# A lookup, interaction and MLP kernel on eight cores: sixteen GpSimd memsets between gathers taken out

## The chip, the cores and the metric

The kernel runs on the 8 cores of one Trainium2 chip. Each core takes 256 of the 2048 samples and works alone; nothing is exchanged. The time of a run is the time in device microseconds of the slowest core.

## What is computed

For each sample, 26 rows of 64 numbers are looked up, one in each of 26 tables (a gather). From there on the reference is, cut to what matters:

```python
x = layer_norm(dense_t @ Wd.T, gd, bd)                       # 128 numbers of a sample
y = layer_norm(einsum('bnd,ed->bne', rows, Ws), gs, bs)      # 26 x 128
y = layer_norm(einsum('bne,pn->bep', y, Wsi), gsi, bsi)      # 128 x 32
T = concatenate([x[:, None, :], swapaxes(y, 1, 2)], axis=1)  # 33 x 128
Z = einsum('bnd,bmd->bnm', T, T)                             # lower triangle: 528 numbers
z = layer_norm(Zflat @ Wl.T, gl, bl) * mask                  # 384 of 512 live
h = relu(concatenate([z, dense_t], 1) @ W_top1 + b_top1)
y = relu(h @ W_top2 + b_top2) @ W_top3
```

All of it is float32. `setup_inputs` also draws the biases and gains, so none of them can be left out.

## The kernel before, in words

**Gathers.** All tables lie in one table in HBM. A core has 256 x 26 rows to fetch. They are cut into 26 tiles of 128 rows, in two streams (two halves of each unit's samples), so there are 52 gathers, each of 128 rows of 256 bytes. GpSimd issues them one by one with an indirect DMA (L331). The tiles are grouped in ten **chunks**; a chunk has its own semaphore `s_landed[c]`. With two gathers to a tile, the chunks hold, in order, 4, 4, 6, 6, 6, 8, 6, 6, 4 and 2 gathers. They are called chunks 0 to 9 here.

**The spacer.** After every gather but those of chunk 0, GpSimd fills a buffer `spacer` of 128x512 with zeros (L338). Nothing reads this buffer. Before each of these memsets GpSimd waits for the one before it by `s_space`, which it set itself. There are 48 of them. GpSimd does nothing else after its first microseconds.

**Work on a chunk.** TensorE transposes a chunk's tiles once it has landed (L350, `transpose_rows`), ScalarE copies them from PSUM (`rowsT`, L651), TensorE multiplies them with a Gram matrix (L360, `row_gram`), VectorE makes a variance for each row from the product and the rows (L938 to L943), ScalarE the reciprocal root (L657), and VectorE scales the rows (L949).

**Work on a unit.** The 256 samples are also cut in eight units of 32 (16 of each stream). For each unit TensorE mixes the scaled rows (L377, `sum_features`), ScalarE copies the result (`usb`, L663), TensorE projects each stream's half (L392, `project`), ScalarE squares (L676), VectorE sums (L957), ScalarE takes the reciprocal root (L683), VectorE normalises (`tx`, L963, `normalise`), TensorE makes the products of a sample's columns (L403), and ScalarE stages them (`zst`, L687). After every second unit VectorE merges the two triangles (L975), and VectorE and ScalarE place them for the next matmul (`zs`, L988 and L699, eight copies each of 32x80, "place_slots"); then TensorE multiplies with `wl` (L423), and the layers on top follow behind the last units.

**Order.** Every engine's program is written out by hand, in one fixed order; an engine that waits holds all that is behind it. Before chunk 0 TensorE has a step over the weights `wl` (L515, `fold_bsi`), which waits for that load. ScalarE then rewrites `wl` before it copies chunk 0. SyncE issues the load of `wl` (1280 KB) once chunk 0 has landed, that of `w1` (1280 KB) once chunk 2 has, and that of `w2` (512 KB) once chunk 3 has. VectorE makes three products for `mix` (L1073, two inputs in SBUF; they cover 3, 4 and 6 tiles, in this order) while GpSimd gathers chunks 1 and 2.

The function that the diff touches:

Of the kernel before, what the change touches and what calls it, by code (L numbers as in the profile page):

```python
# [49 lines left out]
CHUNKS, UNIT_CHUNKS = [], []  # L50
# [53 lines left out]
def build(nc, A, out):  # L104
    with ExitStack() as ctx:
# [6 lines left out]

        ids_sb = sb("ids_sb", [P, 2, STREAMS * TILES], I32)
        packs = {n: sb(n, [P, sum(w for _, w in cols)]) for n, cols in PACKS.items()}
        view = {}
        for n, cols in PACKS.items():
# [170 lines left out]
        def need(eng, s, n):  # L287

            if n > 0:
                eng.wait_ge(s, n)  # L290
# [6 lines left out]
        @blk.sync  # L297
        def _(sp):
            sp.dma_start(ids_sb[:], A["ids"]).then_inc(s_ids, 16)
            sp.dma_start(packs["dense_pack"][:], A["dense_pack"]).then_inc(s_dense, 16)  # L300

            def behind(c):
                sp.wait_ge(s_landed[c], 16 * STREAMS * (CHUNKS[c][1] - CHUNKS[c][0]))

            behind(0)
            sp.dma_start(wl[:].rearrange("p n c -> p (n c)"), A["wl"].rearrange("p n c -> p (n c)")).then_inc(s_wlin, 16)
            sp.dma_start(lower[:], A["lower"]).then_inc(s_wlin, 16)
            behind(2)
            sp.dma_start(w1[:].rearrange("p n c -> p (n c)"), A["w1"].rearrange("p n c -> p (n c)")).then_inc(s_w1, 16)
            behind(3)  # L310
            sp.dma_start(w2[:].rearrange("p n c -> p (n c)"), A["w2"].rearrange("p n c -> p (n c)")).then_inc(s_top, 16)
            sp.dma_start(b1_rows[:], A["b1_rows"]).then_inc(s_b1, 16)
            sp.wait_ge(s_y, len(GROUPS))
            sp.dma_start(out, y[:]).then_inc(s_out, 16)
            sp.wait_ge(s_out, 16)


        @blk.gpsimd
        def _(pool):

            for h in range(STREAMS):
                pool.memset(usb[h][D:], 0.0)
            pool.memset(wcg[D:], 0.0).then_inc(s_zero, 1)
            spaces = 0
            pool.wait_ge(s_zero, 1)
            pool.wait_ge(s_idx, 1)
            for c, (lo, hi) in enumerate(CHUNKS):
                for t in range(lo, hi):
                    for h in range(STREAMS):
                        n = t * STREAMS + h  # L330
                        pool.indirect_dma_start(  # L331
                            rows[:, t, h, :], None, A["table"],
                            bass.IndirectOffsetOnAxis(ap=idx[:, n:n + 1], axis=0),
                        ).then_inc(s_landed[c], 16)
                        if c > 0:
                            need(pool, s_space, spaces)
                            spaces += 1
                            pool.memset(spacer[:], 0.0).then_inc(s_space, 1)  # L338
            for c, (lo, hi) in enumerate(CHUNKS):
                pool.wait_ge(s_landed[c], 16 * STREAMS * (hi - lo))  # L340
# [909 lines left out]
```

## Time and profile before

| what | value |
|---|---|
| median of 3 runs | 132.16 us (131.06 to 132.82) |
| profiled execution | 132.41 us |
| span of its slowest core (core 6) | 130.5 us |
| spans of all cores | 128.5 to 130.5 us |
| TensorE busy | 92.8 us (71%) |
| VectorE busy | 68.1 us (52%) |
| ScalarE busy | 60.3 us (46%) |
| GpSimd busy | 77.9 us (60%) |

The span goes from a core's first to its last instruction. What lies around it is 132.41 - 130.5 = 1.9 us. Busy shares are averages over the whole span; the start, the stretch in which gathers arrive, and the end have different limits, so they are read apart.

### The profile page before, as it was taken

To read this page: it belongs to the slowest core of one execution; us is meant where nothing else is said; L and a number is where in the kernel's file an instruction comes from. 1 tells how busy PE (TensorE), PEld (TensorE's weight loads), DVE (VectorE), ACT (ScalarE), POOL (GpSimd) and SP (SyncE) were. 2 spreads that over 40 slices of the span, in tenths; PEclk is the share of its full clock that TensorE was granted. 3 is DMA by queue.
4 is the path that set the end of the run, shared out by engine and by line. 5 is a ranking of instruction groups with operands and counts; after the bars stand their busy time and mean duration, and the time that the engine had idled before them with its cause. 6 is when DMAs were issued, how large, how long until landed. Compare 5 with 4: busy or idle time off the path is not lost.

```text
span 130.5 us, 2634 instructions; the slowest of 8 cores (128.5 to 130.5 us)
## 1 busy us (share of the span) xinstructions
PE 92.8 (71%) x995; PEld 57.5 (44%) x995; DVE 68.1 (52%) x176; ACT 60.3 (46%) x157; POOL 77.9 (60%) x107
## 2 busy tenths in 40 slices
PE   0036238950456999887965894797699999997993
PEld 0025102210345655643543643515356756756991
DVE  0499768220152466785996056992667896220000
ACT  3100330029411365747692424862659557845233
POOL 4278898888888888888888888888000000000000
PEclk9999999999555589999999869959999999999999
DMA  3921571115815111110110101001000000000000
GB/s 83 202 84 20 170 277 20 20 20 151 290 23 180 25 20 25 23 25 20 20 25 19 21 18 24 18 18 23 10 0 5 0 5 5 0 0 0 5 0 0
DMA packets 2983, 6.18 MB, mean 47 GB/s; under 512 B 1237, under 2 KB 1494, under 8 KB 2714
## 3 DMA queue, kind: packets, MB, share of 16 engines
q1 hardware_dynamic: 874, 3.61, 8.2%
q0 software_dynamic: 1664, 1.71, 6.7%
q10 hardware_dynamic: 432, 0.69, 2.2%
q8 instruction: 8, 0.13, 0.4%
q14 instruction: 5, 0.04, 0.1%
HBM read 6.01 MB, written 0.00 MB: 46 GB/s over the span
## 4 chain that ended last, share of the span: by engine, by line
POOL 58%; PE 24%; issue 8%; DMA 6%; ACT 3%; DVE 0%; POOLq 0%
POOL rows L331 38%; POOL spacer L338 19%; PE p_c L392 3%; DMA rows<-table_in,idx 3%; DMA ids_sb<-ids_in 3%; PE p_q L452 2%; PE p_c L452 2%; PE p_rt L423 2%; PE p_z L403 2%; ACT zT L728 2%; PE p_m L423 2%; PE p_q L473 2%; PE p_c L473 2%; PE p_z L482 1%; PE p_m L482 1%
## 5 line engine op out<-in xcount | busy, mean ns | idle before, releaser
L331 POOL DMA_INDIRECT rows<-table_in,idx x52 | 50.6, 974 | 12.7 <-issue 9.0
L338 POOL MEMSET spacer<- 128x512 f32 x48 | 26.1, 543 | 0.1
L392 PE MATMUL p_c<-usb,wcg 128*128 128x512 f32 x32 | 20.3, 753 | 0.0
L360 PE MATMUL p_q<-gram,rowsT 128*128 128x128 f32 x52 | 10.7, 350 | 8.1 <-ACT rowsT L651 8.1
L938 DVE TENSOR_TENSOR prod<-p_q,rows 128x384 f32<-128x384 f32 (+3 forms) x10 | 5.0, 503 | 18.4 <-PE p_q L360 13.6
L963 DVE TENSOR_TENSOR tx<-p_c,crstd 128x512 f32<-128x512 f32 x16 | 10.7, 687 | 7.1 <-ACT crstd L683 7.0
L676 ACT ACTIVATE csq<-p_c 128x512 f32<-128x512 f32 x16 | 9.5, 597 | 10.2 <-PE p_c L392 9.9
L360 PEld LDWEIGHTS p_q<-gram,rowsT 128*128 128x128 f32 x52 | 8.5, 239 | 10.9 <-issue 7.2
L957 DVE TENSOR_REDUCE cvar<-csq 128x16 f32<-128x512 f32 x16 | 10.9, 682 | 3.4 <-ACT csq L676 3.2
L377 PE MATMUL p_u<-mix,rows_n 128*64 128x192 f32 (+4 forms) x128 | 11.0, 319 | 2.2 <-DVE rows_n L949 1.7
L699 ACT ACTIVATE zs<-zst 32x80 f32<-32x80 f32 (+1 forms) x32 | 10.7, 335 | 1.8 <-DVE zst L975 1.4
L663 ACT ACTIVATE usb<-p_u 64x512 f32<-64x512 f32 x16 | 9.4, 589 | 3.7 <-PE p_u L377 2.9
L377 PEld LDWEIGHTS p_u<-mix,rows_n 128*64 128x64 f32 x128 | 8.5, 147 | 5.6 <-DVE rows_n L949 2.7
L350 PE MATMUL p_rt<-rows_pack,rows 128*128 128x128 f32 x26 | 5.5, 316 | 7.2 <-DMA rows<-table_in,idx 7.2
L988 DVE COPY zs<-zst 32x80 f32<-32x80 f32 (+1 forms) x32 | 9.8, 307 | 0.5
L515 PE MATMUL p_m<-wl,fold_w 128*64 128x512 f32 x10 | 7.5, 923 | 2.5 <-DMA lower<-lower_in 2.5
L392 PEld LDWEIGHTS p_c<-usb,wcg 128*128 128x128 f32 x32 | 6.6, 239 | 4.8 <-issue 3.4
L403 PEld LDWEIGHTS p_z<-tx 128*32 128x32 f32 x512 | 5.5, 110 | 7.3 <-issue 5.4
L350 PEld LDWEIGHTS p_rt<-rows_pack,rows 128*128 128x128 f32 x26 | 3.4, 160 | 11.0 <-DMA rows<-table_in,idx 9.4
L403 PE MATMUL p_z<-tx 128*32 128x34 f32 x512 | 7.2, 198 | 1.0 <-DVE tx L963 0.6
L651 ACT ACTIVATE rowsT<-p_rt 128x384 f32<-128x384 f32 (+3 forms) x10 | 4.4, 443 | 5.2 <-PE p_rt L350 5.1
L423 PE MATMUL p_m<-wl,zs 128*64 128x256 f32 x40 | 5.6, 392 | 1.0 <-issue 1.0
(133 smaller groups left out, 124.7 us busy)
## 6 DMA issues: line engine op xcount, KB each, us to landing
wl<-wl_in SPq DMA_DIRECT2D x1, 1280.0 KB, 7.0
w<-w_in SPq DMA_DIRECT2D x1, 1280.0 KB
rows<-table_in,idx POOLq DMA_INDIRECT x52, 2.7
w<-w_in SPq DMA_DIRECT2D x1, 512.0 KB
dense_pack<-dense_pack_in SPq DMA_DIRECT2D x1, 384.0 KB
rows_pack<-rows_pack_in ACTq DMA_DIRECT2D x1, 256.0 KB, 3.5
mix_pack<-mix_pack_in ACTq DMA_DIRECT2D x1, 247.0 KB
small_pack<-small_pack_in ACTq DMA_DIRECT2D x1, 172.5 KB
```

Of the source, the lines that this page charges most:

```text
L331: pool.indirect_dma_start(rows[:, t, h, :], None, A["table"], bass.IndirectOffsetOnAxis(ap=idx[:, n:n + 1], axis=0),).then_inc(s_landed[c] ...
L338: pool.memset(spacer[:], 0.0).then_inc(s_space, 1)
L360: last = pe.matmul(p_q[:, n * P:(n + 1) * P], rowsT[:, n * P:(n + 1) * P], gram[:].rearrange("p a d -> p (a d)"), start=True, stop=True)
L377: last = pe.matmul(p_u[D * h:D * h + D, (a - US * k) * PROJ:(b + 1 - US * k) * PROJ], rows_n[:, t, h, :], mix[:, t % PERIOD, a - s0:b + 1 ...
L392: pe.matmul(p_c[h][:], wcg[:], usb[h][:], start=True, stop=True).then_inc(s_c_in, 1)
L403: last = pe.matmul(p_z[k % 2][PROJ * b:PROJ * b + PROJ, g * TW:(g + 1) * TW], sample[:, 0:PROJ], sample, start=True, stop=True)
L423: last = pe.matmul(out_bank[n][BS * j:BS * j + BS, 0:CW], zs[:, m, n * BS:(n + 1) * BS], wl[:, m, j * CW:(j + 1) * CW], start=(m == 0), st ...
L676: act.activation(csq[h][:], p_c[h][:].rearrange("p (a b) -> p a b", b=PROJ), ACT.Square, scale=float(PROJ) ** -0.5).then_inc(s_csq, 1)
L699: last = act.activation(dst[PROJ * j:PROJ * j + PROJ, 0:w, b, :], src[:, PLACE * j:PLACE * j + w, :], ACT.Copy)
L957: dve.tensor_reduce(cvar[h][:], csq[h][:], AX.X, ALU.add).then_inc(s_cvar, 1)
L963: dve.tensor_tensor(tx[k % 2][:, US * h:US * h + US, 0:PROJ], p_c[h][:].rearrange("p (s c) -> p s c", c=PROJ), crstd[h][:].unsqueeze(2).to ...
L988: last = dve.tensor_copy(dst[PROJ * j:PROJ * j + PROJ, 0:w, b, :], src[:, PLACE * j:PLACE * j + w, :])
```

## The change

The memset is now issued only in chunks 3 to 7. Chunks 1, 2, 8 and 9 lose it (4 + 6 + 4 + 2 = 16 memsets, with the wait before each); chunk 0 had none. The gathers, their order and all semaphores that other engines wait for stay as they are, and so do the programs of the four other engines.

```diff
                             bass.IndirectOffsetOnAxis(ap=idx[:, n:n + 1], axis=0),
                         ).then_inc(s_landed[c], 16)
-                        if c > 0:
+                        if 2 < c < len(CHUNKS) - 2:
                             need(pool, s_space, spaces)
                             spaces += 1
                             pool.memset(spacer[:], 0.0).then_inc(s_space, 1)
```

On GpSimd, at the start of the gathers, there stands before (`rows` is the destination of a gather):

```order
L331 DMA rows<-table_in,idx 128x64 x5
L338 MEMSET spacer 128x512
L331 DMA rows<-table_in,idx 128x64
L338 MEMSET spacer 128x512
L331 DMA rows<-table_in,idx 128x64
```

and now:

```order
L331 DMA rows<-table_in,idx 128x64 x15
L338 MEMSET spacer 128x512
L331 DMA rows<-table_in,idx 128x64
L338 MEMSET spacer 128x512
L331 DMA rows<-table_in,idx 128x64
```

Where five gathers stood in a row (chunk 0 and the first of chunk 1), there are now fifteen (up to the first of chunk 3).

On GpSimd, at the end of the gathers, there stands now:

```order
L331 DMA rows<-table_in,idx 128x64
L338 MEMSET spacer 128x512
L331 DMA rows<-table_in,idx 128x64
L338 MEMSET spacer 128x512
L331 DMA rows<-table_in,idx 128x64 x6
```

Before, the six last gathers (chunks 8 and 9) had a memset behind each, the very last one included.

## Rows read from the trace of the kernel before

**Rows 1.** The page, part 4: the chain that ended last, shares of the span.
```profile
POOL 58%; PE 24%; issue 8%; DMA 6%; ACT 3%; DVE 0%; POOLq 0%
```

**Rows 2.** The view of all cores: span, mean granted TensorE clock.
```profile
core 5: 129.8 us, clock 0.921
core 6: 130.5 us, clock 0.922
```

**Rows 3.** Timeline of GpSimd, core 6: start us, us, engine, line, operation, [idle before <-releaser].
```profile
6.94 0.94 POOL L331 DMA_INDIRECT rows<-table_in,idx  x1 [0.30 <-issue]
8.19 0.94 POOL L331 DMA_INDIRECT rows<-table_in,idx  x1 [0.30 <-issue]
...
17.78 1.43 POOL L331 DMA_INDIRECT rows<-table_in,idx  x1 [0.16 <-issue]
...
88.06 0.95 POOL L331 DMA_INDIRECT rows<-table_in,idx  x1 [0.17 <-issue]
89.01 0.54 POOL L338 MEMSET spacer<- 128x512 f32 x1
89.72 0.95 POOL L331 DMA_INDIRECT rows<-table_in,idx  x1 [0.17 <-issue]
```

**Rows 4.** The chain of waits, core 6: start us, us, what.
```profile
89.72 3.68 DMA rows<-table_in,idx
```

**Rows 5.** Timeline of TensorE, core 6: transposes of chunks 0 and 5 to 9.
```profile
27.61 0.44 PE L350 MATMUL p_rt<-rows_pack,rows 128*128 128x128 f32 x2
...
62.23 0.66 PE L350 MATMUL p_rt<-rows_pack,rows 128*128 128x128 f32 x4 [0.72 <-DMA rows<-table_in,idx]
...
72.41 0.55 PE L350 MATMUL p_rt<-rows_pack,rows 128*128 128x128 f32 x3 [2.09 <-DMA rows<-table_in,idx]
...
82.23 0.55 PE L350 MATMUL p_rt<-rows_pack,rows 128*128 128x128 f32 x3 [2.02 <-DMA rows<-table_in,idx]
...
88.99 0.44 PE L350 MATMUL p_rt<-rows_pack,rows 128*128 128x128 f32 x2 [1.13 <-DMA rows<-table_in,idx]
...
93.44 0.33 PE L350 MATMUL p_rt<-rows_pack,rows 128*128 128x128 f32 x1 [1.22 <-DMA rows<-table_in,idx]
```

**Rows 6.** Busy time by stretch, core 6: us, PE, PEld, DVE, ACT, POOL, PEclk, DMA, GB/s.
```profile
95.00:120.00 25.00, 24.47 (x312) 16.05 (x310) 14.13 (x49) 16.27 (x46) 0.00 (x0) 1.00 0.01 2
```

**Rows 7.** Timeline of TensorE, core 5, chunks 6 to 9.
```profile
74.01 0.94 PE L360 MATMUL p_q<-gram,rowsT 128*128 128x128 f32 x6
...
78.71 1.25 PE L377 MATMUL p_u<-mix,rows_n 128*64 128x128 f32 x16 [1.65 <-DVE rows_n L949]
82.30 0.55 PE L350 MATMUL p_rt<-rows_pack,rows 128*128 128x128 f32 x3 [2.34 <-DMA rows<-table_in,idx]
...
83.43 1.65 PE L360 MATMUL p_q<-gram,rowsT 128*128 128x128 f32 x6 [0.19 <-ACT rowsT L651]
84.87 2.74 PE L392 MATMUL p_c<-usb,wcg 128*128 128x512 f32 x4
88.96 0.44 PE L350 MATMUL p_rt<-rows_pack,rows 128*128 128x128 f32 x2 [1.35 <-DMA rows<-table_in,idx]
...
92.58 0.33 PE L350 MATMUL p_rt<-rows_pack,rows 128*128 128x128 f32 x1 [0.39 <-DMA rows<-table_in,idx]
```

**Rows 8.** Timeline of ScalarE, core 5, beside chunk 7.
```profile
80.02 1.38 ACT L699 ACTIVATE zs<-zst 32x80 f32<-32x80 f32 x4 [0.88 <-DVE zst L975]
```

**Rows 9.** Timeline of VectorE, core 5, beside chunk 7.
```profile
80.45 3.07 DVE L988 COPY zs<-zst 32x80 f32<-32x80 f32 x8
83.75 0.69 DVE L963 TENSOR_TENSOR tx<-p_c,crstd 128x512 f32<-128x512 f32 x1 [0.22 <-ACT crstd L683]
```

**Rows 10.** Timeline of VectorE, core 6: mix products, copies with GpSimd idle.
```profile
15.50 2.88 DVE L1073 TENSOR_TENSOR mix<-wsic,mix_pack 128x576 f32<-128x576 f32 x3
...
99.33 0.96 DVE L988 COPY zs<-zst 32x80 f32<-32x80 f32 x4
```

**Rows 11.** Timeline of GpSimd, core 5: its longest gather.
```profile
17.16 2.13 POOL L331 DMA_INDIRECT rows<-table_in,idx  x1 [0.17 <-issue]
```

## The prediction

> **What bounds the kernel now.** I read the chain that ended last first. GpSimd has 58% of it [rows 1]: from the first gather to the last one the chain is one gather after another with the memset between, and it leaves GpSimd only at 89.72 us, when the last gather is issued. So I looked for what spaces the gathers. In the timeline of GpSimd a gather takes 0.95 us, a memset 0.54 and the issue gap 0.17, and the next gather starts 89.72 - 88.06 = 1.66 us after the one before. In chunk 0, which has no memset, the step is 8.19 - 6.94 = 1.25 us: 0.94 and a gap of 0.30 [rows 3]. Then the timeline of TensorE, for who waits for the gathers. On core 6 the transposes of chunks 5 to 9 each wait for rows: 0.72, 2.09, 2.02, 1.13 and 1.22 us. Chunk 0, whose four gathers are issued by about 11 us (8.19 and two more steps), is transposed only at 27.61 us, behind the step over `wl`, and up to chunk 4 TensorE never waits for rows: it is working off arrears [rows 5]. After the last chunk the gathers are over and TensorE is dense: 24.47 of the 25 us from 95 on are busy, at full granted clock [rows 6]. So three stretches: to about 61 us the engines bound, from 61 to 93 us the gathers, then TensorE.
>
> **The step that is removed.** A removed memset brings the next gather forward by 1.66 - 1.25 = 0.41 us: the gap grows from 0.17 to 0.30, so less than the 0.54 of the memset is won. Ten are gone before chunk 3, so all gathers of chunks 3 to 7 are issued 10 x 0.41 = 4.1 us earlier. Of the last six, five stand before a gather; the one behind the last gather is worth nothing. The last gather starts 15 x 0.41 = 6.15 us earlier. The bounds of the duration of an unspaced gather are 0.94 us (chunk 0) and 2.13 us (the longest gather, on core 5) [rows 3, 11]; I take 0.94, since the four rows without a memset lie nearest, and correct for the cause of the long ones.
>
> **What holds a gather.** The gather of 17.78 us on core 6 took 1.43, 0.48 more than usual [rows 3]; VectorE ran its three mix products from 15.50 to 18.38 [rows 10]. The last, the longest, ends at 18.38, 0.6 after that gather began. Core 5's 2.13 has 1.18 of such holding [rows 11]. In the changed kernel core 6's gather falls some 1.6 us earlier, about 16.2, and the next starts about 17.4, just when the long product runs, so it is held about 1.0 in place of 0.48. I book 0.5 us of loss: chunks 5 to 7 land 3.6 us earlier, chunk 9 lands 5.6 us earlier. On core 5 the hold can hardly grow. The Trainium skill (SBUF, section "Who interferes with whom") says that a VectorE instruction with two SBUF inputs contends with a GpSimd instruction that reads SBUF; the rows agree, 1.43 and 2.13 against 0.95.
>
> **Core 6, chunk by chunk.** Chunk 6 could be transposed at 72.41 - 2.09 = 70.32 and lands at 68.8: TensorE takes it at once. Chunk 7 lands at 82.23 - 3.6 = 78.6; TensorE would be ready at 80.21 less what it won until then. If the 2.09 us at chunk 6 carry through, that is 78.1, so it starts as it lands, at 78.6. Chunk 8 lands at 88.99 - 3.6 - 4 x 0.41 = 83.75, with TensorE ready at 87.86 - 3.6 = 84.26: so -4.7. Chunk 9 lands at 93.44 - 5.6 = 87.84, TensorE ready at 92.22 - 4.7 = 87.5: it starts at 87.84, 5.6 us earlier. Behind it all is dense, so core 6 ends at 130.5 - 5.6 = 124.9 us. The last gather needs 3.68 us to land, which stays [rows 4].
>
> **Core 5, where the engines take over.** Core 5 has a span of 129.8 us [rows 2] but waits for rows only at chunks 7, 8 and 9: 2.34, 1.35 and 0.39 us [rows 7]. TensorE is through with the mixing at 78.71 + 1.25 = 79.96, so chunk 7 starts there, 2.34 earlier, whatever the gathers do. What the wait covered comes up next:
> - ScalarE places slots from 80.02 to 81.40 [rows 8] before it can copy chunk 7, so its Gram product starts 1.5 us earlier, at 81.9, not 2.3.
> - VectorE places slots until 80.45 + 3.07 = 83.52; only then comes the normalising that stood at 83.75 [rows 9], and the second half's projection needs it: 83.52 + 0.69 = 84.2, and a projection of about 1.0 brings TensorE to 85.2. Before, it was done with these at 84.87 + 2.74 = 87.61 [rows 7], so 2.4 us earlier. Part of that is TensorE itself: the six Gram matmuls took 1.65 us at chunk 7, right behind the wait, and 0.94 at chunk 6, behind none [rows 7].
> - Chunk 8 (landed by 83.9) starts at 85.2, 3.8 us earlier, and chunk 9 some 4.0 earlier, the sum of 2.34, 1.35 and 0.39 being 4.08.
>
> Core 5 ends at 129.8 - 4.0 = 125.8 us and is then the slowest core. With the 1.9 us around the span: 127.7 us. The profiled execution (132.41) is 0.25 above the median of the runs (132.16); I forecast **127.6 us** as the median, 3.5% less.
>
> **What costs nothing.** The load of `w1` starts some 3.6 us earlier, since chunk 2 lands earlier; it meets nothing but gathers. The load of `wl` waits for chunk 0, which is unchanged, but now shares the engines with one or two more gathers of 32 KB; if it lands 0.3 us later, all arrears grow by 0.3 and core 5 ends at 126.1. The six other cores have waits between these two.
>
> **Rivals.**
> 1. *The gathers stay the bound on all cores.* Then core 6 is slowest with 124.9 + 1.9 = 126.8, or 126.3 if the extra hold of 0.5 does not come. For it: without waits more steps may run as fast as chunk 6's Gram product, which gives core 5 more than I count. Against: core 5's rows. Chance 0.20.
> 2. *VectorE and ScalarE take the gain.* At chunk 7 core 5's normalising can move by 0.2 us only [rows 9]. If this sets the pace and only the waits at chunks 8 and 9 are won, the gain is 0.2 + 1.35 + 0.39 = 1.9 and the time 129.8 - 1.9 + 1.9 = 129.8; with a later `wl`, 130.1. Against: chunk 7's normalising is needed only by the second projection. Chance 0.15.
> 3. *VectorE's copies hold the gathers of chunk 8.* These four now run beside the eight copies. The nearest row is 3.07 us for eight, 0.38 each, against 0.96 for four, 0.24 each, with GpSimd idle [rows 9, 10]: it was the copies that got longer, and no gather beside them. If each of four gathers is held one copy, chunk 9 lands 1.5 us later than I say: core 6 ends at 126.4, the time is 128.3. The Trainium skill (SBUF, section "SBUF: two separate sides") has this rule, that copies of VectorE from SBUF to SBUF lock GpSimd out of writing descriptors. It speaks for a smaller gain, and the rows do not bear it out here. Chance 0.05.
> 4. *Slower: unspaced gathers stall.* Only four in a row are shown unspaced; fifteen might pile up while `wl`'s 1280 KB are on the same DMA engines (13 to 20 us), and GpSimd would wait for room. Place: the gathers of chunks 1, 2, 8 and 9. Price: if each takes 2.13 us, as in the row of core 5, the last one starts 15 x (2.13 + 0.30 - 1.66) = 11.6 us later, and the time is 144. It decides from a mean of 1.66 - 0.30 = 1.36 us per unspaced gather on; above that the change loses. For it: both long rows lie in that stretch. Against: the mix products account for both. Chance 0.06.
>
> That the change does nothing at all is out: the order shows 16 memsets fewer.
>
> **How the numbers follow.** Forecast 127.6 with 0.54 (its own range 126.9 to 128.9), rivals 0.20, 0.15, 0.05 and 0.06. A measurement of this kernel can tell about 2% from no change, 129.5 us and 134.8 us. Below 129.5: the forecast, rival 1, rival 3, and a small part of rival 2: 0.54 + 0.20 + 0.05 + 0.02 = 0.81, rounded down to 0.80. Within 2%: most of rival 2 and the mild end of rival 4, 0.15. Slower: 0.05. The range reaches from 126.0 (rival 1 with its hold gone) to 129.9 (rival 2), which leaves out rival 4 and the edges.
>
> **What would show it.** Unspaced gathers in steps of 1.25 us and 0.95 long; the first gather of chunk 3 3.6 to 4.5 us earlier, the last one about 5.6; one gather near 17 us held by the mix products. On TensorE no wait for rows at chunks 5 and 6, short ones at 7 to 9 on cores like 6, none or nearly none on cores like 5; the span's end as much earlier as chunk 9's transpose. I am wrong if unspaced gathers are longer than 1.3 us, if chunk 9's transpose comes less than 3 us earlier on the slowest core, or if a load lands later and moves chunk 0.

## The result

The changed kernel takes 135.82 us (median of 4 runs, 135.09 to 136.2), the kernel before, on the same chip, 132.27 us (4 runs, 131.06 to 132.82). The ratio is 1.026, with a 95% interval of 1.017 to 1.036: slower, where 127.6 us were forecast. In some runs below one die is slower than the other at a lower granted clock, which can't be told from a disturbance of the chip by the times alone; where most runs of a kernel are so, no ratio is given, and the time is the median of all its runs. The profiled execution took 135.91 us. The view of all cores of the changed kernel (span, mean granted TensorE clock) shows that this is not one story but two:

```profile
core 0: 123.8 us, clock 0.931
core 1: 124.2 us, clock 0.918
core 2: 124.2 us, clock 0.918
core 3: 124.5 us, clock 0.918
core 4: 129.3 us, clock 0.908
core 5: 134.1 us, clock 0.911
core 6: 126.5 us, clock 0.919
core 7: 129.6 us, clock 0.921
```

Cores 0 to 3, one die, end at 123.8 to 124.5 us. That is what was forecast, and a little more. Cores 4 to 7, the other die, end at 126.5 to 134.1, though they run the same program. The page (of core 5) has in part 4, the chain that ended last, and in part 5, the costliest groups (busy us, mean ns of one, idle before):

```profile
PE 57%; issue 23%; ACT 7%; DVE 6%; another core or an unknown queue 5%; ACTq 1%
...
L331 POOL DMA_INDIRECT rows<-table_in,idx x52 | 51.0, 982 | 13.9 <-issue 10.2
```

GpSimd led the chain before with 58% [rows 1]; now it is no longer in the line of shares. "Issue", time in which an engine waits for nothing that the profile shows, went from 8% to 23%, and a new entry, "another core or an unknown queue", has 5%. No cores exchange anything in this kernel, so that name alone is a sign. The mean gather is 982 ns long: the gathers did not stall.

**An undisturbed core.** The timeline of GpSimd on core 0 (start us, duration us, then what the engine sat idle for and who released it):

```profile
15.63 1.19 POOL L331 DMA_INDIRECT rows<-table_in,idx  x1 [0.30 <-issue]
17.12 1.83 POOL L331 DMA_INDIRECT rows<-table_in,idx  x1 [0.30 <-issue]
...
77.24 0.97 POOL L331 DMA_INDIRECT rows<-table_in,idx  x1 [0.17 <-issue]
78.52 0.94 POOL L331 DMA_INDIRECT rows<-table_in,idx  x1 [0.30 <-issue]
79.77 0.94 POOL L331 DMA_INDIRECT rows<-table_in,idx  x1 [0.30 <-issue]
```

An unspaced gather is 0.94 long and its step 79.77 - 78.52 = 1.25 us, as in chunk 0 before [rows 3]. Two gathers near 17 us are held: 1.19 and 1.83. TensorE's transposes of chunks 7 and 9 on the same core, and below them that of chunk 9 on this core before the change:

```profile
78.03 0.55 PE L350 MATMUL p_rt<-rows_pack,rows 128*128 128x128 f32 x3 [3.38 <-DMA rows<-table_in,idx]
...
86.70 0.33 PE L350 MATMUL p_rt<-rows_pack,rows 128*128 128x128 f32 x1
```

```profile
91.42 0.33 PE L350 MATMUL p_rt<-rows_pack,rows 128*128 128x128 f32 x1 [0.26 <-DMA rows<-table_in,idx]
```

One wait for rows is left on core 0, 3.38 us at chunk 7; chunks 5, 6, 8 and 9 have none. (Cores 1 to 3 wait 2.61 to 3.68 us at chunk 7 and also 1.40 to 1.94 us at chunk 6, core 2 0.40 us at chunk 5; none waits at chunks 8 and 9.) Chunk 9 is transposed at 86.70, against 91.42 before.

**A disturbed core.** Core 5: the timelines of TensorE (`sum_features` of one unit, then the transposes of chunks 7, 8 and 9), of ScalarE and of GpSimd.

```profile
80.27 0.90 PE L377 MATMUL p_u<-mix,rows_n 128*64 128x128 f32 x8 [1.48 <-DVE rows_n L949]
81.58 0.56 PE L377 MATMUL p_u<-mix,rows_n 128*64 128x192 f32 x4 [0.41 <-issue]
83.06 0.48 PE L377 MATMUL p_u<-mix,rows_n 128*64 128x96 f32 x3 [0.92 <-issue]
85.27 0.32 PE L377 MATMUL p_u<-mix,rows_n 128*64 128x96 f32 x1 [1.73 <-issue]
85.52 0.90 PE L350 MATMUL p_rt<-rows_pack,rows 128*128 128x128 f32 x3
...
93.85 0.38 PE L350 MATMUL p_rt<-rows_pack,rows 128*128 128x128 f32 x2
...
96.96 0.33 PE L350 MATMUL p_rt<-rows_pack,rows 128*128 128x128 f32 x1
```

```profile
86.17 0.26 ACT L669 ACTIVATE tx<-xT 128x32 f32<-128x32 f32 x1 [6.18 <-remote]
```

```profile
83.18 0.94 POOL L331 DMA_INDIRECT rows<-table_in,idx  x1 [0.27 <-issue]
```

ScalarE copies `xT` into `tx` only at 86.17, after 6.18 idle us whose end is put down to "remote": the profile saw no engine of this core give the signal in that time. The copy waits for a signal of TensorE (`s_z_in`), given behind matmuls that ended at 78.78, so it comes 7.4 us late. TensorE itself goes on until 81.17, then stutters: three more pieces with 0.41, 0.92 and 1.73 us of "issue" before them, in a series that took 1.25 us in one go before [rows 7]. The chain of waits of core 5 (start us, duration us, what) and its busy time by stretch (us; PE, PEld, DVE, ACT, POOL; clock; DMA share; GB/s):

```profile
79.41 0.58 ACT csq L676
79.99 6.16 another core or an unknown queue
```

```profile
80.00:90.00 10.00, 4.07 (x52) 2.49 (x53) 3.48 (x13) 2.87 (x10) 3.31 (x4) 0.64 0.09 16
```

In the ten us from 80 on TensorE is busy for 4.07 us, VectorE for 3.48, ScalarE for 2.87, and the granted clock of TensorE falls to 0.64 (at the kernel before it was busy 6.16 there, at 0.83). GpSimd's last gather starts at 83.18, and 2.99 us later everything moves again. On core 6 the same can be read with one signal alone: TensorE's Gram product, then VectorE's product `prod`, which waits for `s_q_in`, the Gram product's signal, and for nothing else.

```profile
78.85 1.65 PE L360 MATMUL p_q<-gram,rowsT 128*128 128x128 f32 x6
80.29 3.22 PE L392 MATMUL p_c<-usb,wcg 128*128 128x512 f32 x4
```

```profile
85.13 0.56 DVE L938 TENSOR_TENSOR prod<-p_q,rows 128x384 f32<-128x384 f32 x1 [5.28 <-remote]
```

The Gram product begins at 78.85 and has 1.65 us of work, so it ends at 80.5; TensorE has by then gone on to its next matmuls (80.29). VectorE, idle for 5.28 us, takes it up at 85.13, 4.6 us after its end and 2.3 us after the last gather's start (82.81). On cores 4 and 7 VectorE is idle for 5.45 and 5.90 us before the same product. I call this a **hold**: TensorE has gone on to its next work, and its signal reaches VectorE and ScalarE late. The number in a bracket is the whole idle time of the waiting engine; how late the signal is, is counted from the end of TensorE's work.

**It was there before, small.** The kernel before, core 5, ScalarE and then TensorE:

```profile
54.54 0.26 ACT L669 ACTIVATE tx<-xT 128x32 f32<-128x32 f32 x1 [2.03 <-remote]
...
65.31 0.60 ACT L651 ACTIVATE rowsT<-p_rt 128x512 f32<-128x512 f32 x1 [1.06 <-remote]
```

```profile
65.96 1.16 PE L360 MATMUL p_q<-gram,rowsT 128*128 128x128 f32 x8 [1.35 <-issue]
```

The same two names, "remote" and "issue", for 1.1 to 2.0 us. Core 7 had such waits too (1.92 and 1.91 us the longest); behind 28 us the six other cores had no wait on "remote" of 0.5 us or more.

### The profile page after: what moved, and what is told of

The parts are those of the page before. It is cut to its first block, busy times and chain, and to the rows that moved or that the text cites. A ratio compares the mean times of both kernels' runs of the same rounds, so it can differ in the third digit from the quotient of the medians.

```text
span 134.1 us, 2618 instructions; the slowest of 8 cores (123.8 to 134.1 us)
## 1 busy us (share of the span) xinstructions
PE 92.5 (69%) x995; PEld 58.3 (43%) x995; DVE 66.5 (50%) x176; ACT 59.9 (45%) x157; POOL 69.6 (52%) x91
## 2 busy tenths in 40 slices
DMA packets 2983, 6.18 MB, mean 46 GB/s; under 512 B 1237, under 2 KB 1494, under 8 KB 2714
## 4 chain that ended last, share of the span: by engine, by line
PE 57%; issue 23%; ACT 7%; DVE 6%; another core or an unknown queue 5%; ACTq 1%
PE p_q L360 9%; PE p_c L392 8%; PE p_u L377 7%; PE p_m L515 6%; PE p_m L423 4%; PE p_z L403 4%; PE p_q L452 2%; PE p_rt L350 2%; PE p_c L452 2%; PE p_rt L423 2%; ACT zT L728 2%; PE p_c L473 1%; PE p_q L473 1%; PE p_z L482 1%
## 5 line engine op out<-in xcount | busy, mean ns | idle before, releaser
L392 PE MATMUL p_c<-usb,wcg 128*128 128x512 f32 x32 | 18.0, 674 | 0.5 <-issue 0.5
L338 POOL MEMSET spacer<- 128x512 f32 x32 | 17.3, 541 | 0.1
L377 PE MATMUL p_u<-mix,rows_n 128*64 128x192 f32 (+4 forms) x128 | 12.0, 324 | 7.5 <-issue 4.8
L403 PEld LDWEIGHTS p_z<-tx 128*32 128x32 f32 x512 | 6.1, 113 | 9.9 <-issue 7.0
L403 PE MATMUL p_z<-tx 128*32 128x34 f32 x512 | 8.1, 202 | 3.3 <-issue 2.0
L988 DVE COPY zs<-zst 32x80 f32<-32x80 f32 (+1 forms) x32 | 8.4, 262 | 0.5
L949 DVE TENSOR_TENSOR rows_n<-rows,rrstd 128x384 f32<-128x384 f32 (+3 forms) x10 | 5.0, 500 | 2.8 <-ACT rrstd L657 2.0
L669 ACT ACTIVATE tx<-xT 128x32 f32<-128x32 f32 x8 | 2.0, 261 | 9.6 <-remote 9.5
(133 smaller groups left out, 125.9 us busy)
```

The costliest lines, as they stand in the source:

```text
L377: last = pe.matmul(p_u[D * h:D * h + D, (a - US * k) * PROJ:(b + 1 - US * k) * PROJ], rows_n[:, t, h, :], mix[:, t % PERIOD, a - s0:b + 1 ...
L392: pe.matmul(p_c[h][:], wcg[:], usb[h][:], start=True, stop=True).then_inc(s_c_in, 1)
L403: last = pe.matmul(p_z[k % 2][PROJ * b:PROJ * b + PROJ, g * TW:(g + 1) * TW], sample[:, 0:PROJ], sample, start=True, stop=True)
```

## The experiments

Three theories stood against each other at the start. **A**: gathers issued densely by GpSimd delay the signals that TensorE gives, on one of the two dies. **B**: arrears do it; TensorE, which hardly waits for rows any more, gives its signals faster than they are passed on, whatever the gathers do at the end. **C**: an accident of the chip or the run. The later expectations split A (is it the pause, the pace, the rows or the gather instructions) and ask after other DMA traffic; each says what its letters mean. Every kernel was run beside the kernel before on its chip, whose medians were 131.57 to 132.27 us.

### The two halves of the change, all of it, and the change again

```diff
-                        if c > 0:
+                        if c > 2:                        # e1_front: chunks 1, 2 lose it
+                        if 0 < c < len(CHUNKS) - 2:      # e2_back: chunks 8, 9 lose it
+                        if c < 0:                        # e3_none: all lose it
+                        if 2 < c < len(CHUNKS) - 2:      # e4_again: the change
```

> Only the ten memsets of chunks 1 and 2 are gone; chunks 8 and 9 keep theirs. The changed kernel lost its time on cores 4 to 7, where from about 80 to 86 us VectorE and ScalarE waited 3.6 to 6.2 us for signals that TensorE should have given long before. Theory A (the six unspaced gathers at the end hold up TensorE's signals on cores 4 to 7): no such wait here, last gather 15 - 5 = 10 steps of 0.41 us earlier, all cores near 126.5 us, time about 128. Theory B (arrears: TensorE, which no longer waits for rows, issues its small matmuls faster than its signals are passed on, whatever the gathers do at the end): the wait of 5 to 6 us stays, cores 4 to 7 at 128 to 134, time about 134. Theory C (chance of the chip): no repetition of any sort, 128.

> Only the six memsets of chunks 8 and 9 are gone; chunks 1 and 2 keep theirs. Theory A: the late wait of about 5 us stands on cores 4 to 7, at the last six gathers, now at about 83 to 90 us, and the time is 133 to 137, slower than before; cores 0 to 3 end 2 us earlier than before (5 x 0.41), near 127. Theory B: arrears are as in the kernel before until chunk 7, so little of the late wait, all cores near 128.5, time about 130.4.

> No memset behind any gather. Gathers in steps of 1.25 us throughout, the last one about 47 x 0.41 - 0.5 = 18.8 us earlier than before. Theory A: signals are held on cores 4 to 7 all the time that gathers run, from 13 to about 72 us, most of all in the dense stretch from 45 us on; these cores at 135 us or more, cores 0 to 3 bound by the engines at perhaps 118. Theory B: the same picture on cores 4 to 7 (nothing waits for rows any more, arrears are largest), but the waits spread to where the small matmuls stand, also after the last gather, 75 to 100 us.

> The changed kernel itself once more, beside the others on one chip. Theories A and B: again 135 to 136 us, with cores 4 to 7 at 127 to 134 and cores 0 to 3 near 124. Theory C (chance of the chip that ran it first): another picture, all cores near 124.5 to 126, time about 127.6.

Before on this chip: 132.06 us. **e1_front** took 130.96, 127.77, 131.28 and 131.38 us (median 131.12). Seven cores of the profiled execution end at 124.9 to 126.2, core 3 at 129.2, and core 3 is the one with holds, of VectorE for one:

```profile
62.40 0.69 DVE L963 TENSOR_TENSOR tx<-p_c,crstd 128x512 f32<-128x512 f32 x1 [2.46 <-remote]
```

In the one run of 127.77 us core 3 ends at 125.9 like the rest: this is what the ten memsets are worth where no hold comes, 3.2%. **e2_back** took 135.49 us, ratio 1.029 (1.022 to 1.035): the six memsets at the end, alone, lose about all that the change loses. Two of its cores, one of each die (the disturbed die is die 0 on this chip):

```profile
core 3: 133.1 us, clock 0.872
core 4: 127.4 us, clock 0.905
```

On cores 0 to 3 VectorE is idle for 5.4 to 5.8 us before it takes up a Gram product, until 89.8 to 90.3, again 2.4 to 3.1 us after the last gather's start (86.95 to 87.56). **e4_again** took 136.71, 136.36, 132.31 and 136.78 us: the loss is no accident of the first measurement, though once it stayed away. **e3_none** took 161.17 us, 29 us more than before. Its dies:

```profile
die 0 (median of its cores): 157.5 us, clock 0.828
die 1 (median of its cores): 118.5 us, clock 0.942
```

Die 1, without any memset, ends at 118.5 us, 10 us ahead of the first core of the kernel before (128.5 to 130.5). Die 0, with the same program, ends at 157.5. Core 3 of e3_none, busy time by stretch, and below it core 4 in the first of these stretches:

```profile
60.00:70.00 10.00, 0.36 (x2) 0.06 (x1) 0.00 (x0) 0.00 (x0) 7.84 (x9) 0.50 0.15 27
70.00:80.00 10.00, 0.00 (x0) 0.00 (x0) 0.00 (x0) 0.00 (x0) 0.04 (x1) 0.50 0.02 3
```

```profile
60.00:70.00 10.00, 8.98 (x123) 5.59 (x122) 6.99 (x16) 7.04 (x20) 7.56 (x9) 1.00 0.14 26
```

From 70 to 80 us nothing works on core 3 at all, and its last gather was issued at 69.10. The last pieces before the silence and the first behind it, of TensorE, ScalarE and VectorE:

```profile
58.71 1.65 PE L360 MATMUL p_q<-gram,rowsT 128*128 128x128 f32 x6 [5.88 <-issue]
```

```profile
58.17 0.49 ACT L651 ACTIVATE rowsT<-p_rt 128x384 f32<-128x384 f32 x1 [8.14 <-issue]
```

```profile
81.58 0.56 DVE L938 TENSOR_TENSOR prod<-p_q,rows 128x384 f32<-128x384 f32 x1 [31.10 <-remote]
```

ScalarE finished copying `rowsT` at 58.66 and TensorE took it at 58.71: a signal from ScalarE to TensorE takes its usual time. TensorE's answer, due at 60.36, reaches VectorE at 81.58, 21 us late. So the hold has a direction, and it lasts beyond the last gather, here by 12.5 us. The low clock is a consequence: it stands at 0.50 while TensorE has nothing to do. Theory C is out, since the loss came back on a second chip. So is theory B as it was stated: e1_front keeps the arrears and has no late hold of 5 us on any core, e2_back has it on four, and the other die works off the same arrears without a hold. Both halves play a part, the last one most.

### How dense is too dense

```diff
-                            pool.memset(spacer[:], 0.0).then_inc(s_space, 1)
+                            pool.memset(spacer[:, 0:128], 0.0).then_inc(s_space, 1)   # f1_short
+                            pool.memset(spacer[:, 0:256], 0.0).then_inc(s_space, 1)   # f2_half
-                        if c > 0:
+                        if c > 3:                                                     # g1_front3
```

> A memset of a quarter of the width (128x128) behind every gather but chunk 0's, so GpSimd pauses after each gather, but the step falls only to about 0.95 + 0.17 + 0.2 = 1.32 us. The run without any memset held TensorE's signals on one die for up to 41 us (spans 156 to 159 us there, 118 to 120 on the other). Theory A1 (the pause itself, or the engine change behind a gather, frees the signals): no hold, both dies near 118 to 120, time about 121. Theory A2 (the pace of gathers counts): still far above what is drained at a step of 1.66; the disturbed die at 145 to 157 us, the other at 118 to 120.

> The same with a memset of half the width (128x256), step about 1.43 us. Theory A1: no hold, time about 123. Theory A2: the hold grows with the pace, so between the quarter width and the kernel before: the disturbed die at 135 to 148 us, the other about 121.

> No memset in chunks 1, 2 and 3; all others keep theirs, at the end too. The run with only the first ten gone showed no late hold, spans of 125 to 126 us on both dies but for one core at 129.2. If unspaced gathers do no harm before about 35 us, while TensorE sends few signals: last gather another 6 x 0.41 = 2.5 us earlier, most cores at 123.5 to 125, bounded by the engines, the worst at 127 to 129, time 127 to 130.5. If the row of 20 fills something up that the spaced gathers can't drain: holds of 2 us and more on one die between 35 and 66 us, time 131 to 136.

Before on this chip: 131.57 us. With the whole memset the step is 1.66 us. **f2_half** has 1.44 us (on its core 3 one gather at 64.65, the next at 66.09) and took 155.67 us; **f1_short** has 1.34 and took 160.14. The undisturbed die's median spans are 120.0 and 118.8, the disturbed one's 149.2 and 156.0. A step of 1.44 all along already brings most of the loss of e3_none: whatever spacing is needed lies close to the 1.66 of the kernel before. f1_short showed one thing more. Its GpSimd waits before each memset for the signal of its own memset before. On core 1:

```profile
69.58 0.20 POOL L338 MEMSET spacer<- 128x128 f32 x1 [0.16 <-POOL spacer L338]
69.94 0.95 POOL L331 DMA_INDIRECT rows<-table_in,idx  x1 [0.15 <-issue]
71.75 0.20 POOL L338 MEMSET spacer<- 128x128 f32 x1 [0.86 <-remote]
```

The first of these memsets ends at 69.78, and the next, which waits for nothing but that signal and the gather (over at 70.89), starts at 71.75: GpSimd's own signal took 1.97 us to come back to it. Sixteen waits of GpSimd for its own signal (0.15 to 1.24 us) stand in the traces of three cores of the disturbed die between 25 and 95 us, none on the other die. TensorE's signals are not the only ones that come late, then; they are those that come latest.

**g1_front3** leaves 21 gathers in a row unspaced in place of 15 and spaces all the rest. It took 144.84 us. VectorE on its core 3, and TensorE's Gram product for the first of these lines:

```profile
37.59 0.42 DVE L938 TENSOR_TENSOR prod<-p_q,rows 128x256 f32<-128x256 f32 x1 [11.27 <-remote]
...
48.52 0.42 DVE L938 TENSOR_TENSOR prod<-p_q,rows 128x256 f32<-128x256 f32 x1 [9.08 <-remote]
```

```profile
31.95 1.20 PE L360 MATMUL p_q<-gram,rowsT 128*128 128x128 f32 x4 [6.18 <-issue]
```

Most of the first idle time stands there in the kernel before too (6.88 us on its core 5), but the Gram product ends at 33.15 and is taken up at 37.59, 4.4 us late. This first hold comes right behind the last unspaced gather, which starts at 31.18 on this core; more follow, and the one that ends at 61.22, with 10.92 us idle and 6.8 of them behind the end of the Gram product, comes when the gathers have long been 1.66 apart. Fifteen in a row (e1_front) cost one core 3.3 us (129.2 against 125.9 in the run without a hold); 21 cost core 3 some 20 us against the other die (143.0 against 122.3 to 123.2), and the kernel 13 us against the kernel before. That reads as if something fills up and empties slowly at a step of 1.66.

### A pause in between, and rows against instructions

```diff
+                if c == len(CHUNKS) - 2:                                              # f4_pause, on the change
+                    pool.wait_ge(s_landed[c - 1], 16 * STREAMS * (CHUNKS[c - 1][1] - CHUNKS[c - 1][0]))

-                            rows[:, t, h, :], None, A["table"],
-                            bass.IndirectOffsetOnAxis(ap=idx[:, n:n + 1], axis=0),
+                            rows[0:64, t, h, :], None, A["table"],                     # h1_halfrows, i1_half_none
+                            bass.IndirectOffsetOnAxis(ap=idx[0:64, n:n + 1], axis=0),
-                        if c > 0:
+                        if c < 0:                                                     # i1_half_none only

+            for i in range(24):                                                       # h2_plain, SyncE
+                sp.dma_start(extra[:], A["table"][P * i:P * i + P, :]).then_inc(s_extra, 16)
+                sp.wait_ge(s_extra, 16 * (i + 1))
```

> The changed kernel, with one pause more: before chunk 8 GpSimd waits until chunk 7 has landed, about 2.4 us after its last gather was issued, where it went on after 1 us. The six gathers of chunks 8 and 9 stay unspaced. Theory A3 (gathers fill up something that is drained slowly; what counts is how full it is): the six gathers start 1.4 us later and find it a little emptier, the hold shrinks from 5 or 6 us to perhaps 3, disturbed die at 128 to 131. Theory A4 (a row of unspaced gathers holds the signals while it runs and until its last one has landed): the hold stays as long, 5 to 6 us, 1.4 us later, disturbed die at 128 to 136, time 136 to 138. Undisturbed die 125.5 in both.

> Every gather fetches 64 rows in place of 128 (rows 64 to 127 of each tile are filled with zeros at the start, so half the lookups are left out), and a full memset stands behind each gather but chunk 0's. If GpSimd's gather gets shorter in proportion, to about 0.55 us, the step is 0.55 + 0.17 + 0.54 = 1.26 us, that of the unspaced full gather. Theory D (what is drained too slowly comes from the rows that are fetched, their descriptors and landings): half of them in the same time, no hold, both dies at 118 to 121, time about 121. Theory I (it comes from GpSimd's gather instructions and their completions, 52 of each in both): the disturbed die is held like at a step of 1.25 with memsets, 145 to 158 us. If the gather stays near 0.95 us, the step is 1.66 and the run tells nothing of the pace.

> Gathers of 64 rows in place of 128 and no memset behind any of them (rows 64 to 127 are zeros from the start, so half the lookups are left out). A gather of 64 rows took 0.91 us where one of 128 takes 0.95, so the step is about 1.17 to 1.21, that of the run without memsets. Theory D (fetched rows, their descriptors and landings count, in GpSimd's own queue): half of them per us, less than the kernel before has, so no hold, both dies at 118 to 121, time about 121. Theory I (gather instructions or their completions count, at whatever size): as without memsets, the disturbed die at 150 to 160, the other at 117 to 120.

> The kernel before with 24 plain loads more, issued by SyncE one after another (each waits until the one before has landed, some 2 us) from about 40 us on, each of 128 rows of 256 bytes into a buffer that nothing reads. They make the rows fetched per us as many or more than unspaced gathers do, while GpSimd works as before. Theory D1 (any fetched rows count): TensorE's signals are held on one die from about 45 to 90 us, that die at 138 to 155, the other near 130. Theory G (only GpSimd's own gathers count): no hold beyond that of the kernel before, all cores 128.5 to 131.

**f4_pause** took 136.13 us against 131.57. On core 2 GpSimd's pause came out at 1.25 us, where a gap is 0.30, and the hold came all the same (and on cores 0 and 3, with 5.18 and 4.94 us idle):

```profile
87.58 0.56 DVE L940 TENSOR_TENSOR prod<-p_q,rows 128x384 f32<-128x384 f32 x1 [6.61 <-remote]
```

The last gather starts at 85.24 there, so this hold too ends 2.3 us behind it. On core 1 it took another form: TensorE itself ran single matmuls from 81 to 86.6 us, with 0.56, 1.26, 1.23 and 0.91 us of "issue" between them. A pause of this length before the last six gathers does not help.

**h1_halfrows**, which like i1_half_none leaves half of the lookups out, was meant to raise the pace with half the rows and says little: a gather of 64 rows took 0.91 us where one of 128 takes 0.95, so the pace hardly rose (step 1.61), and it took 133.28 and 136.77 us, with one core (7) at 134.9 and the others at 125.5 to 127.2. **i1_half_none** is its other end: half the rows, no memset, a step of 1.17 to 1.21 us. It took 160.88 us, the dies at 157.8 and 118.4, the same as e3_none with twice the rows (157.5 and 118.5). It fetches some 54 rows a us (64 in 1.19) where the kernel before fetches 77 (128 in 1.66) without such a hold: it is not the rows or bytes that bring it, but the pace of the gather instructions. **h2_plain** adds 24 loads of 128 rows of 256 bytes from SyncE, which is 3456 more packets on the other queue and raises the traffic between 50 and 90 us from some 21 to some 38 GB/s. It took 134.39 us, ratio 1.019 (1.014 to 1.025). Its die medians stand at 129.5 and 129.9. The slow core is core 7 with 132.5; it has waits on "remote" of up to 1.97 us on ScalarE, such as the kernel before had (2.03), and one of 3.55 us on VectorE, which that one had not. There is no broad hold: other DMA traffic is out as its cause, though it cost some 2% here.

### The mildest version, and three small memsets

```diff
-                        if c > 0:
+                        if 1 < c < len(CHUNKS) - 1:      # g2_ends: only chunks 1 and 9 lose it

-                            pool.memset(spacer[:], 0.0).then_inc(s_space, 1)
+                            for i in range(3):                                         # i2_three
+                                last = pool.memset(spacer[:, 128 * i:128 * (i + 1)], 0.0)
+                            last.then_inc(s_space, 1)
```

> Only the memsets of chunk 1 (four) and of chunk 9 (two) are gone: 4 + 1 = 5 steps of 0.41 us, the last gather 2.0 us earlier. Ten gathers less a memset at the start held nothing back on most cores and six at the end held 5 us; if the hold needs a long row of unspaced gathers or arrears, four and two stay below it, all cores at 127 to 128.5, time 129.5 to 130.3, a little faster than before. If any unspaced gather near the end holds the signals, the disturbed die shows a wait of 1 to 3 us at 86 to 90 us and the time is 131.5 to 133.

> The kernel before with three memsets of 128x128 in place of the one of 128x512 behind each gather, so GpSimd runs four instructions where it ran two, and the step stays near 0.95 + 0.17 + 3 x 0.2 = 1.7 us. If any dense row of GpSimd instructions holds the signals: the disturbed die at 135 us and more. If it is the pace of gathers: as before, all cores 128 to 131, time 131 to 133, moved only by the step (0.05 us more or less in each of 47 steps are 2.4 us).

**i2_three** took 137.66 and 137.86 us, ratio 1.045 (1.041 to 1.049). Three memsets of 128x128 are over after 0.50 us, so its step is 1.62 and not 1.66. One core carries the loss (core 0 for comparison):

```profile
core 0: 127.7 us, clock 0.933
core 1: 135.8 us, clock 0.887
```

Core 1 has holds of 2.79, 2.67, 1.94 and 2.47 us. Whether it is the 0.04 us that does this, or that GpSimd issues three memsets where there was one, this run does not separate. h1_halfrows speaks for the 0.04: with one memset and the same step of 1.62 it also had one core behind all others, by 7.7 us in its profiled run (134.9 against 127.2). But core 7 of that chip lagged once in the kernel before too (133.5 us in one run of eleven), so this is weak support. **g2_ends**, on a chip where before takes 131.97 us, took 130.36 us (6 runs, 129.12 to 132.73): ratio 0.983, interval 0.978 to 0.988. It is faster than the kernel before.

```profile
core 0: 125.8 us, clock 0.919
...
core 4: 128.9 us, clock 0.920
```

Its slowest cores are at 127.4 to 128.9. Core 7 still has one hold of 3.76 us at 76.64. So the spacer can be thinned by six of 48 with a small gain; by the ten of chunks 1 and 2 it is a gain of less than 1% in the median (e1_front), by sixteen a loss.

## Why the prediction was wrong

By its own steps:

- **The step that is removed**: right. 1.66 to 1.25 us, gathers 0.94 long; on the odd cores the gap is 0.27 and the step 1.21.
- **What holds a gather**: right. The two held gathers of core 0 took 1.19 and 1.83 us, before 1.05 and 1.43 there: 0.54 us more, where 0.5 was booked. The longer one ends 0.82 us behind the last mix product in both kernels (18.52 against 17.70 before, 18.95 against 18.13 now). The Trainium skill's rule (SBUF, section "Who interferes with whom") agrees with these rows again.
- **Core 6 and core 5, chunk by chunk**: right in direction on the undisturbed die, with misses in size. There the waits at chunks 8 and 9 are gone, at chunk 5 all but 0.40 us on one core, while chunk 7 keeps 2.61 to 3.68 us and chunk 6 keeps 1.40 to 1.94 us on three cores of four, where none was expected; and cores end at 123.8 to 124.5, where 124.9 and 125.8 were worked out, so the engines cost less than I had booked for a core like core 5. With 124.5 + 1.9 the time would have been 126.4, the number of rival 1. Core 6 itself kept to the account until its hold: chunk 7 was transposed at 77.36 where I had 78.6, chunk 9 at 89.36 where I had 87.84. Core 5 did not: chunk 7 was transposed at 85.52 where I had 79.96, chunk 9 at 96.96 where I had 88.6. The 8.3 us between its span of 134.1 and the 125.8 worked out are these: 5.6 at chunk 7 (1.6 of them by 80.27 us, when the mixing began that had begun at 78.71 before, behind smaller holds of up to 1.94 us idle; the rest by the long hold), and 2.7 to 2.8 more up to chunk 9, with a granted clock of 0.64 and 0.84 where it was 0.83 and 1.00 before. Behind chunk 9 it takes 37.1 us, as before (129.8 - 92.58 = 37.2).
- **What costs nothing: this is the step that failed.** I looked for costs of the denser gathers in the gathers themselves, in `wl` and in VectorE, and booked none anywhere else. Those were indeed free: chunk 0 is transposed between 24.07 and 26.45 us on the eight cores, before between 23.02 and 27.61, so the load of `wl` did not move it. That GpSimd's pace could touch the signals between the other engines had no term and no rival, and it took 5.3 to 6.2 us of idle time in a single hold on each of cores 4 to 7, which end at 126.5 to 134.1 where the other die ends at 123.8 to 124.5. The slowest core's chunk 9 came 4.4 us later, not 4.0 earlier. The trace of before did show the thing: waits on "remote" and "issue" of 2.03, 1.06 and 1.35 us on core 5, in a kernel without any exchange between cores. I read those rows' cores for waits on rows alone.
- **The four unspaced rows of chunk 0 stood for fifteen, and for six late ones.** For the gather's length they did. For the rest they could not. Against the kernel before, a run of 15 from the start still won 0.9 us in the median (e1_front), 21 lost 13 (g1_front3), and six at the end of a long series lost 3.4 (e2_back).
- **Rivals.** Rival 1 has the number of the undisturbed die, but not quite its mechanism: the last wait for rows there is at chunk 7, and chunks 8 and 9 are taken up without one. Rivals 2 and 3 did not come; the eight copies of rival 3 run from 75.03 to 77.88 us on core 0, so chunk 8's unspaced gathers, from 78.52 on, mostly come behind them, and the two gathers that do run beside them (75.57 and 77.24) took 0.97 us, 0.02 more than usual. Of the Trainium skill's rule (SBUF, section "SBUF: two separate sides") these rows show no more than that; it was again the copies that got longer, 0.36 us each against 0.24 with GpSimd idle. Rival 4 had the sign and not the mechanism: gathers did not stall and wait for room, they went through on time and the other engines of one die stood still.

**What is shown, and what is not.** Shown: the loss follows the pace of the gather instructions (1.66 us nearly free, 1.44 all along +24 us, 1.34 +29, 1.21 to 1.25 +29), not rows or bytes, and it sits in signals that reach another engine late, on one die; in e3_none, f1_short, f2_half, i1_half_none and g1_front3 no core of the other die has a single wait of VectorE or ScalarE on "remote". Whether a third GpSimd instruction between gathers counts like a shorter step is open (i2_three). Also open: what it is that fills up. The traces name only "remote", "issue" and "another core or an unknown queue". A backlog in whatever carries signals on that die would fit the late emptying and the returns of 1.97 us on GpSimd; no run here opened it up. The rows can't tell a signal that is passed on late from a TensorE that can't finish its work: TensorE itself stuttered too, on core 5 of the result and on core 1 of f4_pause. One rival stands untested: the recording. Every run on record has the spans and granted clocks of its cores, so all were recorded, and if the recording has a part in the backlog, an unrecorded kernel may lose less or nothing. Nor is it known why the odd cores are hit first (cores 5 and 7 before, core 3 in e1_front, 1 and 3 in g1_front3): their unspaced step is shorter, 1.21 against 1.25, but cores 5 and 7 of the kernel before had the same 1.66 as the others.

## What to carry to other kernels

An engine that is doing nothing useful may still be setting a pace that others need. Before taking spacing out, look for waits on "remote", "issue" or "another core or an unknown queue" in the kernel as it is, on every core and not only on the slowest; where they last a microsecond or more in a kernel that exchanges nothing between cores, they are a warning, though their size (1 to 2 us here) did not tell that of the loss. And read both dies of the result apart: here one showed the whole expected gain, some 5 us (median span 124.2 us against 129.0 before), and the other hid it behind a loss.

## What the runs showed of the hardware

- Gathers (indirect DMAs of GpSimd) at a step of 1.2 to 1.45 us went with idle times of VectorE and ScalarE before TensorE's signals of up to 41.20 us (e3_none, core 2, where the signal came 36.4 us behind the end of the Gram product), on one die of the chip and not on the other; which die it is differs (cores 4 to 7 in the first result, cores 0 to 3 on three other chips).
- A gather of 64 rows takes 0.91 us on GpSimd, one of 128 rows 0.95: the time is the instruction's, hardly the rows'.
- The cores of an undisturbed die without any spacing end at 117.8 to 119.8 us (e3_none), some 10 us under the kernel before (128.5 to 130.5). That is what the spacing costs.
